# Reordering the fourth slot of an attention pair, the first row maxima and the top-k rounds

## The edit

In each pair's fourth slot, the values of the head before are now computed ahead of the row of maxima and of the third block of row maxima. In the projections, the maxima of head 0 are computed beside the last two key products, those of head 1 beside the values; the rows of both heads are sent there, and the loads of heads 2 and 3 are two steps apart. All eight top-k rounds of batch 1 lie in the attention, six slots apart (two were in the projections, six were four slots apart), and its gather and stacking move from slots 25 and 47 to 48, 56 and 63. The index arithmetic runs ahead of the transposes that read it, and the stacking of gathered queries is split into its GpSimd part and its transposes. The zeros of `GT` are written behind that part.

```diff
--- before.py
+++ after.py
@@ -578,10 +578,13 @@
                         if c % 2 == 1:
                             ln_work()
                         topk_step(12 * g4 + 4 * n + c)
+                        if g4 == 3 and n == 1 and c >= 2:
+                            first_maxima(c - 4, None)
                         if g4 == 3 and n == 0 and c == 1:
                             load_head(0, kv_b0)
                             load_head(1, kv_b0)
                             load_v(0, kv_b0)
+                m_keys = m_p
                 for j in range(4):
                     pi, pb, pfree = pj.take()
                     for k in range(4):
@@ -603,28 +606,35 @@
                     if g4 == 3:
                         if j == 3:
                             fence_ps.extend([m_p, m_v, Q_last(Q, "act")])
-                        first_maxima(j)
+                        first_maxima(j, m_keys)
                 HT.busy[hti].append(m_p)
 
 
-            def first_maxima(j):
-
-                if j == 0:
-                    m_last = Q_last(Q, "pe")
-                    W_.busy[:] = [qtp.busy[0] + m_nrm[-1:], tp.busy[0] + tp.busy[1]]
+            def first_maxima(at, m_keys):
+
+                if at == -2:
+                    W_.busy[1] = tp.busy[0] + tp.busy[1]
+                if at < 0:
+                    row_max(0, at + 2, 1)
+                if at == 0:
+                    row_shift(0, W_, 1)
                     for r, w in ((QS, WQK[0][0]), (KS, WQK[1][0])):
                         for h in range(2):
                             r.bufs.append(w[0:97, 2 * h:2 * h + 2, :].rearrange("p k n -> p (k n)"))
-                            r.busy.append([m_last])
+                            r.busy.append([m_keys])
                             r.slots.append(slot())
                     for i in (2, 3):
                         m_krow.append(do("pool", lambda g, b=KS.bufs[i]: g.memset(f(b[96:97, :]), -1.0),
-                                         [m_last, Q_last(Q, "pool")]))
+                                         [m_keys, Q_last(Q, "pool")]))
                     load_head(2, kv_b0)
+                if at == 1:
+                    W_.busy[0] = qtp.busy[0] + m_nrm[-1:]
+                    row_max(1, 0, 1)
+                if at == 2:
+                    row_max(1, 1, 0)
                     load_head(3, kv_b0)
-                if j == 2:
-                    row_shift(0, W_, 0)
-                row_max(j // 2, j % 2, 1 - j % 2)
+                if at == 3:
+                    row_shift(1, W_, 1)
 
             tk = [{} for _ in range(2)]
 
@@ -643,14 +653,14 @@
 
                 if u % 2 == 0 and 18 <= u < 34:
                     topk_round(0, (u - 18) // 2)
+                if u == 34:
+                    topk_ids(0)
                 if u == 35:
                     ti, tb, tfree = tp.take()
                     tp.busy[ti].append(topk_rows(0, tb, tfree))
                     gather_q(0, qt_b0)
-                if u in (41, 43):
-                    topk_round(1, (u - 41) // 2)
-
-            def topk_rows(b, tb, tfree):
+
+            def topk_ids(b):
 
                 F_, D_, S_f, E_ = IDF[b], FD[b], FS[b], EQ[b]
                 a = copy("dve", F_[:, :], TI[b][:, :], [tk[b]["m"]])
@@ -664,6 +674,12 @@
                 s_ = tt(S_f[:, 0, :], D_[:, 0, :], E_[:, 0, :], ALU.add, [a3, af])
                 s_ = tt(S_f[:, 0, :], S_f[:, 0, :], E_[:, 1, :], ALU.add, [s_])
                 s_ = copy("dve", S_f[:, 1, :], S_f[:, 0, :], [s_])
+                tk[b]["ids"] = (af, s_)
+
+            def topk_rows(b, tb, tfree):
+
+                D_, S_f = FD[b], FS[b]
+                af, s_ = tk[b]["ids"]
                 tr(tb[:, 0:16], D_[:, :, :].rearrange("p a b -> p (a b)"), ident[0:16, 0:16], [af] + tfree)
                 m_t = tr(tb[:, 16:32], S_f[:, :, :].rearrange("p a b -> p (a b)"), ident[0:16, 0:16], [s_], mark=True)
                 for o, dst in ((0, IG), (16, ISC)):
@@ -757,8 +773,6 @@
             O_ = Ring(banks[3:4], first=fence_ps)
             begun = fence
             m_krows = {i: m for i, m in enumerate(m_krow)}
-            m_zgt = do("pool", lambda g: g.memset(f(GT[:, :, 64:128]), 0.0), fence + [Q_last(Q, "pool")])
-
             def late_rows():
 
                 k0 = Q_last(Q, "pool")
@@ -770,21 +784,29 @@
                     k0 = do("pool", lambda g, b=b: g.memset(b[0:64, 8, :], 0.0), [k0])
                     m_vzero.append(k0)
 
+            stacked = {}
+
+            def stack_split(b):
+                r = slice(8 * b, 8 * b + 8)
+                a1 = copy("pool", GS[:, :, 32:64], G[:, r, :], gm[8 * b + 4:8 * b + 8] + fence_ps + gs_busy + [Q_last(Q, "pool")])
+                a2 = copy("pool", GS[:, :, 64:96], G[:, r, :], [a1])
+                a3 = tt(GS[:, :, 0:32], G[:, r, :], f(GS[:, :, 32:64]), ALU.subtract, [a2], e="pool")
+                if b == 0:
+                    m_zgt.append(do("pool", lambda g: g.memset(f(GT[:, :, 64:128]), 0.0), begun + [a3]))
+                stacked[b] = [a2, a3]
+
             def stack_q(b):
                 r = slice(8 * b, 8 * b + 8)
-                a1 = copy("pool", GS[:, :, 32:64], G[:, r, :], gm[8 * b + 4:8 * b + 8] + begun + gs_busy)
-                a2 = copy("pool", GS[:, :, 64:96], G[:, r, :], [a1])
-                a3 = tt(GS[:, :, 0:32], G[:, r, :], f(GS[:, :, 32:64]), ALU.subtract, [a2], e="pool")
                 wi, wb, wfree = W_.take()
                 for k in range(8):
                     m_t = tr(wb[0:96, k * P:(k + 1) * P], f(GS[:, k, :]), ident[:, :],
-                             [a2, a3] + wfree + begun, mark=(k == 7))
+                             stacked[b] + wfree + begun, mark=(k == 7))
                 gs_busy[:] = [m_t]
                 m_gt[b] = copy("act", GT[:, r, :].rearrange("p r (z t) -> p r z t", z=3)[:, :, 0:3:2, :],
                                wb[0:96, :].rearrange("p (r z t) -> p r z t", r=8, z=2), [m_t] + begun)
                 W_.busy[wi].append(m_gt[b])
 
-            gs_busy = []
+            gs_busy, m_zgt = [], []
             ct, ctx_stored, gp = {}, {}, {}
 
             UNITS = (((1, 0, 0, 256), (5, 512, 256, 512)),
@@ -875,7 +897,7 @@
                         hd = heads[2 * i + s]
                         m_s = mm(wb[:, c * 512:(c + 1) * 512], GT[:, i, 64 * s:64 * s + 128],
                                  hd["k"][0:96, c * 512:(c + 1) * 512], s == 0, s == 1,
-                                 [hd["mk"], m_gt[i // 8], m_zgt] + wfree, mark=(c == 1))
+                                 [hd["mk"], m_gt[i // 8]] + m_zgt + wfree, mark=(c == 1))
                         if c == 1:
                             KS.busy[hd["ki"]].append(m_s)
                 m_x = red(sg[:, 0:1], wb[:, :], ALU.max, [m_s] + sgfree)
@@ -970,9 +992,11 @@
                 ST_.busy[ti].append(topk_rows(1, tb, tfree))
                 gather_q(1, begun)
 
-            chores = {1: late_rows, 25: rows_1, 47: lambda: stack_q(1)}
-            for r in range(2, 8):
-                chores[4 * r - 6] = lambda r=r: topk_round(1, r)
+            chores = {1: late_rows, 46: lambda: topk_ids(1), 48: rows_1, 56: lambda: stack_split(1),
+                      63: lambda: stack_q(1)}
+            for r in range(8):
+                chores[6 * r + 3] = lambda r=r: topk_round(1, r)
+            stack_split(0)
             for b in busy13 + busy2:
                 b += begun
 
@@ -991,15 +1015,12 @@
                     if k == 7 and 2 <= i < 8:
                         (load_13 if i < 5 else load_2)(0, (i - 2) % 3)
                     local_scores(g // 4, k % 4)
-                    if k in ROW_MAX and i < 15:
+                    if k in ROW_MAX and k != 4 and i < 15:
                         row_max(2 * i + 2 + ROW_MAX[k][0], ROW_MAX[k][1])
                     if g == 1:
-                        row_shift(1, ST_)
                         stack_q(0)
                     if k == 1 + late:
                         global_scores(i)
-                if k == 4 and i < 15:
-                    row_shift(2 * i + 2, ST_)
                 if k == 7 and i < 15:
                     row_shift(2 * i + 3, ST_)
                 if g >= 5 and g % 4 == 1:
@@ -1007,6 +1028,9 @@
                 if g >= 4 and g % 4 == 0:
                     for u in range(4):
                         local_values(g // 4 - 1, u)
+                if k == 4 and i < 15:
+                    row_shift(2 * i + 2, ST_)
+                    row_max(2 * i + 2 + ROW_MAX[k][0], ROW_MAX[k][1])
                 for p in (i - 1, i):
                     if 0 <= p < 16:
                         at = g - 8 * p - (1 if p == 0 else 0)
```

## The program it belongs to

```python
x = x + _layernorm(attn(_layernorm(x), Wq, bq, Wk, bk, Wv, bv))
x = x + _layernorm(moe(_layernorm(x), Wg, W1, W3, W2, sw1, sw3, sw2))
# in attn, with q, k, v split into heads:
ctx = _local_attention(q, k, v)             # block i sees keys [128 i - 64, 128 i + 192)
_, top_idx = jax.lax.top_k(norm(q), 62)
idx = concatenate([0, top_idx, 1023])
g_probs = softmax(take(q, idx) @ k.T / sqrt(32))
ctx = ctx.at[bn, bh, idx].set(g_probs @ v)
```

## The kernel as it stood

| what | value |
|---|---|
| median of 3 runs | 918.34 us (917.76 to 922.8) |
| the profiled execution | 917.62 us, span 915.9 us |
| TensorE busy (page, part 1) | 830.7 us, 91% |
| VectorE busy | 574.4 us, 63% |
| ScalarE busy | 401.6 us, 44% |
| GpSimd busy | 139.1 us, 15% |
| chain that ended last | TensorE 76%, VectorE 12%, ScalarE 4%, DMA 3% |

### One profiled run, no edit

One profiled execution on the slowest core, in us unless ns is written; L12 is line 12 of the kernel. 1 busy time (PEld: TensorE's weight loads), 2 busy tenths in 40 slices (PEclk: granted clock), 3 DMA queues, 4 the chain that ended last, 5 costly groups with the idle time before them and its releaser, 6 DMA issues.

```text
span 915.9 us, 13743 instructions
## 1 busy us (share of the span) xinstructions
PE 830.7 (91%) x5060; PEld 680.6 (74%) x5060; DVE 574.4 (63%) x1230; ACT 401.6 (44%) x771; POOL 139.1 (15%) x199
## 2 busy tenths in 40 slices
PE   2999998979989999898969989989999999999994
PEld 2676766656767877676758778789999999887873
DVE  5545995447955465656348764436667777748565
ACT  2424232314445555454554334346666666623120
POOL 4000002120031001111112662100000000012232
PEclk9999999987989999899979899989999999999996
DMA  6696544874558566754025872256777777645443
GB/s 205 186 302 205 188 144 148 246 227 113 142 145 226 165 192 166 191 160 113 19 71 167 293 253 96 72 182 207 222 225 220 217 222 226 201 149 177 145 140 125
DMA packets 117442, 162.38 MB, mean 177 GB/s; under 512 B 17316, under 2 KB 65188, under 8 KB 117376
## 3 DMA queue, kind: packets, MB, share of 16 engines
q1 hardware_dynamic: 113792, 153.54, 55.2%
q0 software_dynamic: 3584, 7.97, 3.0%
HBM read 107.24 MB, written 55.05 MB: 177 GB/s over the span
## 4 chain that ended last, share of the span: by engine, by line
PE 76%; DVE 12%; ACT 4%; DMA 3%; issue 2%; POOL 1%; SPq 1%; DVEq 0%; POOLq 0%; ACTq 0%
PE bank L163 48%; PE wide L163 22%; PE wide L167 4%; PE bank L167 3%; DVE SG L160 2%; ACT PG L157 1%; DMA H<-scr_oe,FG 1%; DVE STC L273 1%; DVE XT L149 1%; DMA QSe<-MR 1%; DVE CX L1357 1%; DMA scr_xd<-H,FSI 1%; DMA scr_v<-vt 1%; DVE SIL L149 1%; DVE CX L154 1%
## 5 line engine op out<-in xcount | busy, mean ns | idle before, releaser
L163 PE MATMUL bank<-XT,W13H 128*128 128x256 f32 (+1 forms) x1056 | 244.2, 326 | 3.1 <-DVE XT L149 3.1
L163 PEld LDWEIGHTS bank<-XT,W13H 128*128 128x128 f32 x1056 | 177.0, 192 | 19.2 <-ACT W13H L145 1.9
L163 PE MATMUL bank<-XT,W13L 128*128 128x256 f32 (+1 forms) x528 | 170.5, 323 | 0.0
L163 PE MATMUL wide<-W2H,HH 128*128 128x512 f32 x352 | 120.5, 409 | 3.8 <-DVE CX L1357 3.6
L160 DVE TENSOR_REDUCE MX<-wide 128x1 f32<-128x192 f32 (+1 forms) x128 | 77.8, 649 | 71.0 <-PE wide L163 71.0
L163 PEld LDWEIGHTS bank<-XT,W13L 128*128 128x128 f32 x528 | 101.3, 192 | 8.3
L157 ACT ACTIVATE PT<-bank 128x512 f32<-128x512 f32 x128 | 72.5, 594 | 31.2 <-PE bank L163 31.0
L163 PEld LDWEIGHTS wide<-W2H,HH 128*128 128x128 f32 x352 | 69.8, 198 | 20.7 <-DVE CX L1357 5.3
L149 DVE TENSOR_TENSOR SIL<-bank,SIL 128x256 f32<-128x256 f32 (+1 forms) x72 | 36.8, 511 | 73.8 <-ACT SIL L157 73.2
L157 ACT ACTIVATE SIL<-bank 128x256 f32<-128x256 f32 (+1 forms) x72 | 32.7, 454 | 109.8 <-PE bank L163 108.7
L163 PE MATMUL wide<-W2L,HH 128*128 128x512 f32 x192 | 77.9, 406 | 0.0
(11 more groups left out here) (201 smaller groups left out, 1534.1 us busy)
## 6 DMA issues: line engine op xcount, KB each, us to landing
R<-in_L_ffn_W_dram SPq DMA_DIRECT2D x48, 512.0 KB, 5.3
scr_q<-hl SPq DMA_DIRECT2D x16, 512.0 KB, 4.3
scr_k<-hl SPq DMA_DIRECT2D x16, 512.0 KB, 3.8
R<-in_L_ffn_sw_dram SPq DMA_DIRECT2D x12, 512.0 KB, 4.3
QSe<-scr_q SPq DMA_DIRECT2D x36, 128.0 KB, 3.0
KSe<-scr_k SPq DMA_DIRECT2D x36, 128.0 KB, 3.3
scr_v<-vt SPq DMA_DIRECT2D x16, 272.0 KB, 2.1
R<-_attn_hidden_states_dram SPq DMA_DIRECT2D x16, 256.0 KB, 3.9
```

What stands on the lines that cost most here:

```text
L163: return do("pe", lambda g: g.matmul(ps, a, b, start=start, stop=stop, skip_group_check=True), after, mark=mark)
```

## Expected

TensorE was taken to bound the end of the projections and the attention pairs, losing time to idle spots and half clock. The terms 7 + 2 + 2.5 + 11 + 9 - 2.5 = 29 us gave 889 us, between 877 and 903.

## Measured

Faster: a run takes 1.6% less time than it did.

The changed kernel takes 905.19 us (median of 4 runs, 901.58 to 906.39) beside 918.89 us before: a ratio of 0.984 (95% interval 0.980 to 0.988), 13.7 us less. The profiled execution took 906.39 us. It is faster, but by about half of what was forecast.

What follows compares the result with a forecast made beforehand.

Steps and rivals of the forecast that it cites:

- the new order in the fourth slot: Fourth slot of each attention pair: values ahead hide the wait for the global exponential and prevent most clock falls, 11 + 9 us.
- the top-k rounds: Attention pairs: eight rounds in six pairs instead of six in three bring VectorE near TensorE's time, 2.5 us lost.
- the wait: Fourth slot: values ahead hide the 1.10 us idle, at most 1.09 us a pair, about 11 us over 15 pairs.
- the clock: Seven pair stretches: clock falls after such waits cost about 1.8 us each; 9 us counted, as some should stay.
- The hand-over: End of projections: earlier row of head 0, spread loads, two top-k rounds moved; 3 us idle plus 4 us clock gained.
- the index arithmetic of batch 0: Gap at 149 us: index arithmetic moved ahead of its transposes gains 2 us.
- The index arithmetic of batch 1: Long stretch after 258 us: index arithmetic moved ahead of its transposes gains about 2.5 us.
- The rival named in the prediction: Attention pairs: later global maxima only move the wait, more clock falls, 1.5 us a pair, 925 us; chance of slower 0.02.

## Review

### Why the prediction was wrong

The forecast was 889 us between 877 and 903, a gain of 29; the kernel took 905.19 us, a gain of 14 (ratio 0.984, 0.980 to 0.988). The direction was right. The gain that came is mainly that of the new order in the fourth slot, 7 us when it is the only change. The gain that is missing fell to two steps: the sum had no term for the gather of batch 1's query rows, which costs the changed kernel 10 us, by the medians 5 more than the kernel before, and it put the top-k rounds at 2.5 us when two of them, ahead of row maxima, cost 3 to 5 us beyond that.

**The main cause of the measured gain: the order of the fourth slot.** Before, TensorE computed row maxima into a buffer that the global exponential had to free, waited 1.10 us for it, and then ran 20 value matmuls that had no need of it. With the values first, a clean pair takes 13.6 to 13.7 us where it took 14.2, and the clock falls that followed the wait are mostly gone: from pair 7 to pair 15 the eight stretches take 115.8 us for 124.4. This order alone on the kernel before gave 908.97 us (ratio 0.992, 0.989 to 0.996); all of the change without it gave 919.81 us (1.000, 0.997 to 1.003), nothing. The forecast for it was 20 us over 15 pairs (11 for the wait and 9 for the clock), 1.33 us each; the undisturbed stretches show 8.6 / 8 = 1.08 us. That step held in kind and nearly in size. The wait was not hidden in full, as the forecast had it: 0.53 us of it is now a wait for the head before to be finished, and over the attention such waits fell from 18.2 to 10.8 us.

**The term that was missing: the gather.** The forecast had no price for the gather of batch 1's query rows, eight indirect DMAs that GpSimd issues. In the changed kernel's trace, TensorE, ScalarE and VectorE stop between 304 and 311 us, just as these DMAs run, and the stretch takes 23.2 us. Without this gather (batch 1's global attention then works with batch 0's query rows) the changed kernel took 894.68 us (0.974, 0.971 to 0.976), 10 us less, and the stretch 15.1 us. The kernel before without its gather took 913.94 us (0.995, 0.993 to 0.998), 4 us less. So by the medians the change made the gather about 5 us dearer, with an interval from under 1 to 10 us. Where the kernel before pays its 4 us is not shown: its profiled execution has no stall, and its stretches are the same with and without the gather. The stall is not tied to the new slot: with the top-k back in its old slots the kernel took 904.52 us, with a stretch of 24.2 us there. Nor to the loads of values beside it: with the gather 7 us later the stretch still took 22.3 us (loads of heads lay beside it there too, and are not ruled out). Nor to the new order: with the old one it took 24.2 us. With the eight DMAs in three groups spread over slots, the two stretches around them took 33.2 us for 37.7. Shown is that these DMAs cause it; how a gather can hold up TensorE is open. The trace records few completions (semaphore events) of the engines there, 5 from 300 to 310 us where the ten us before and after have 51 and 41, so it can't be told which engine was stopped first. The one execution with this gather and no stall, that of the kernel before, is also the one whose trace has more semaphore events than all others, 13852 beside 12863 to 13143 in the nine others of nearly the same program; without the gather, executions with 13106 and 13143 had no stall either. So the recording may have a part in the stall, and no run here separates the two. The Trainium skill, NOTIFIC — the notification-queue block, section 7.1 "Overflow: three behaviours, one of which stalls the engine", says that the path which writes such records can hold back the engines that make them; whether that happened here no run shows.

**The term that was mis-sized: the top-k rounds.** The forecast was that eight rounds in six pairs, with VectorE near its limit there, cost 2.5 us more than the six before. It looked at VectorE's sum and not at what queues behind a round. Six slots apart, two rounds fall in the second slot of a pair, ahead of the row maxima whose transpose TensorE needs in the fourth: TensorE waits 2.95 us and 2.70 us, and the stretches take 17.4 and 18.1 us. With these two rounds one slot later, the kernel took 900.36 us (0.981, 0.978 to 0.984) and the stretches 16.4 and 15.5 us, VectorE as busy as ever. That is 3.6 us by the trace, 5 us by the medians and 3 us by the ratios, whose intervals overlap.

**The hand-over.** Forecast were 7 us at the end of the projections and 2 us from the index arithmetic of batch 0. The first global reduction starts at 202.1 us for 208.5, 6.4 us earlier, the second 8.2 us earlier, as the clock comes back sooner too; so this step nearly held. No gap is left near 149 us, where TensorE had been busy for 0.52 of 2 us. But TensorE still waits 2.55 us for the store of the last values, and the clock still falls: 10 us at 0.50 instead of 17. The Trainium skill, TensorE: Matmul & The Clock Gate, Part 1 "The HAM clock gate", describes the half rate as the state that activity lifts; the trace agrees in kind, with 0.50 behind the idle time and 1.00 again after TensorE had worked from 197 to 206.5 us without a pause.

**The index arithmetic of batch 1.** Forecast were 2.5 us. The stretch that held it went from 19.8 to 15.2 us, 4.7 us with the clock that no longer fell; the kernel before has the 19.8 us without its gather too, so the gather is no part of them. They were 5.6 us over a clean pair of 14.2. Where this work lies now, the stretch takes 15.1 us with the gather left out, 1.5 over a clean pair of 13.6. That is a gain of about 4 us, an estimate from these two differences: the step held, on the low side.

**The sum.** Of the 15 us that are missing, about 5 by the medians (8 by the stretches of the traces) are the gather's extra cost, 3 to 5 the two rounds ahead of the maxima, and 4 the fourth slot (1.33 us a pair forecast, 1.08 found, over 15 pairs). The hand-over is 1 us short, and the index arithmetic gave 1 to 2 us more than forecast. The terms of the fourth slot, the hand-over and the index arithmetic are read from one trace each. The rival named in the prediction, a wait that only moves so that every pair gets slower, did not come about: the clean pairs are shorter. Its time of 925 us does not follow from its terms either; 1.5 us for each of 15 pairs, against the 9 us that the other terms gain, is 932.

### What to carry to other kernels

When a serial job of one engine is spread over a pipeline, look not at that engine's sum but at what stands right behind each piece in its queue: one slot decided 1.0 to 2.6 us here. Work that waits for nothing goes ahead of work that waits for a slow chain, all the more on an engine whose clock falls after a wait. And price a burst of indirect DMAs by leaving it out once and timing several runs: the trace of the kernel before shows nothing of the 4 us that its medians put on the gather.

### What the runs showed of the hardware

- Eight indirect DMAs of 128 rows, 1.25 us apart, stretched the pair beside them to 22.3 to 24.8 us in six profiled executions, where it takes 15.1 us without them, though TensorE, ScalarE and VectorE did not wait for their data (the 15.1 us are of the changed kernel, with the gather left out); in the kernel before, they did not show in the trace. Each of the eight takes GpSimd 0.94 to 1.00 us to issue. The Trainium skill, DMA: Bandwidth & Descriptors, section "Latency and other measured facts", puts the emission overhead of GpSimd's path at about 1 us; the trace agrees.
- GpSimd's queue ran ahead of the slots: a gather moved five slots later in the program started only as much later as the scatter put ahead of it, 303.29 us for 296.30.
- Falls of the clock weighed about as much here as the short waits themselves: between the first and the last global reduction, TensorE's busy time fell from 214.4 to 208.0 us for the same 1742 matmuls, with the granted clock at 0.93 and 0.95, while its waits at the fourth slot fell from 18.2 to 10.8 us.
- How long the clock stays down is not set by the program alone. Behind the same wait for the store at the hand-over (2.28 to 2.70 us), TensorE ran at 0.50 for 10.2 us in three profiled executions and for 3.4 us in three others, with the same program up to the first global reduction; the second one then started 14.0 to 14.6 us and 13.6 to 13.8 us after the first. What decides between the two is not shown.
